# One ScalarE table set for logarithm and exponential, and every table load written by name

## The diff under test

Every function of ScalarE that needs a table calls `table(name)`, which writes a load when the set differs from the one loaded last. Ln and Exp both take `natural_log_exp_and_others`, Gelu takes `gelu_and_others`, Silu `silu_and_others`. A load written by hand replaces the compiler's. The order of the calls and their waits stay as they are. The calls not shown are of the same kind: `ROOT_SET` in every function with Ln or Exp, `GELU_SET` with Gelu, `SILU_SET` with Silu, at the start of the function or, in `ffn_task`, ahead of the ACTIVATE.

```diff
+GELU_SET, SILU_SET, ROOT_SET = "gelu_and_others", "silu_and_others", "natural_log_exp_and_others"
...
         @block.scalar
         def _(act):
+            loaded = None
+
+            def table(name):
+
+                nonlocal loaded
+                if loaded != name:
+                    act.preload_act_table_set(name)
+                    loaded = name
+
...
             def l0_std(b, c):
+                table(ROOT_SET)
                 act.wait_ge(li_var.sem, li_var.at(b, c + 1))
                 root = lin_bank(b, c)
                 act.activation(root, root, ACT.Ln, bias=eps[:]).then_inc(li_ln.sem, 1)
...
                     act.wait_ge(h_f.sem, h_f.at(b, k - 1))
+                    table(SILU_SET)
                     act.activation(sa[:, m % 2], bank[:, 0], ACT.Silu, scale=col("w1_s", m))\
                         .then_inc(silu_a.sem, 1)
...
                         act.wait_ge(g1_lo.sem, g1_lo.at(b, k - 1))
+                    table(GELU_SET)
                     act.activation(tf[:, m % 2], first_square[m], ACT.Gelu, scale=s_g1[:, m:m + 1])\
                         .then_inc(g1_f.sem, 1)
...
             def softplus(b, c):
+                table(ROOT_SET)
 
                 act.wait_ge(z_done.sem, z_done.at(b, KD * (c + 1)))
...
             def decay(b, k):
+                table(ROOT_SET)
                 c, n = divmod(k, NS)
...
             def expert_silu(b, r):
+                table(SILU_SET)
                 act.wait_ge(gmin_done.sem, gmin_done.at(b, r + 1))
```

## What the kernel has to compute

```python
xn = _layernorm(x)                                   # Ln, Exp
s = attn0(xn)        # two wavelet levels, elu(h) + 1 (Exp), layer_norm (Ln, Exp)
h = silu(tlin(xn, w1, w1_s)) * tlin(xn, w2, w2_s)    # Silu
h = gelu(tlin(h, h1, h1_s)); h = gelu(tlin(h, h2, h2_s))   # Gelu
x = x + s * silu(tlin(h, w3, w3_s))                  # Silu

xn = _layernorm(x); xn1 = layernorm(xn, ln1_g, ln1_b)      # Ln, Exp
delta = softplus(xn1 @ Wd.T + bd)                    # Exp, Ln
h = exp(delta * A) * h + delta * B * xn1             # Exp; the scan over 1024 positions, 16 states
normed = layernorm(ssm_out, ln2_g, ln2_b)            # Ln, Exp
s = gelu(normed @ W1.T + b1) @ W2.T + b2 + ssm_out   # Gelu
nf = xn * rsqrt(mean(xn ** 2) + eps)                 # Ln, Exp
w = softmax(top2(nf @ gate))                         # Exp
act = g * sigmoid(ALPHA * g) * (lin + 1)             # Silu, 8 experts
x = x + s * silu(xn + experts(act) @ w)              # Silu
```

## Where the time went without the edit

| | |
|---|---|
| median of 3 runs | 1728.51 us (1723.22 to 1730.93) |
| span of the profiled execution | 1725.3 us |
| TensorE busy | 1420.9 us (82%) |
| VectorE busy | 1403.6 us (81%) |
| ScalarE busy | 1118.5 us (65%) |
| GpSimd busy | 984.5 us (57%) |
| table loads on ScalarE, all lines together | 239, at 1283 ns each |

### Profiler output for the unedited kernel

How to read it: one execution, slowest core, us unless ns; L and a number is a source line. 1 busy time by engine, 2 the same in 40 slices (tenths; PEclk the granted TensorE clock), 3 DMA queues, 4 the chain that set the end, 5 groups by cost and what they waited for, 6 DMA issues and landing times. The chain is left out here.

```text
span 1725.3 us, 16460 instructions
## 1 busy us (share of the span) xinstructions
PE 1420.9 (82%) x5229; PEld 622.9 (36%) x5296; DVE 1403.6 (81%) x1736; ACT 1118.5 (65%) x1563; POOL 984.5 (57%) x616
## 2 busy tenths in 40 slices
PE   4989989898998879898998789888998763555787
PEld 1444434434443334443443334443443321111333
DVE  2673369999789979999889979989879978999964
ACT  3626678868537768868537768878546854565664
POOL 2143155766208975766307975766406964786675
PEclk8999999999999999999999999999999975686989
DMA  8001000000101000000100100000100300000000
GB/s 191 16 0 61 1 13 1 14 11 1 74 13 37 25 25 1 0 25 0 74 13 20 42 25 1 1 25 1 74 13 0 135 25 0 1 0 1 0 13 13
DMA packets 12600, 42.43 MB, mean 25 GB/s; under 512 B 1866, under 2 KB 1890, under 8 KB 10466
## 3 DMA queue, kind: packets, MB, share of 16 engines
q1 hardware_dynamic: 11698, 35.08, 5.6%
q0 software_dynamic: 816, 6.30, 1.7%
HBM read 38.23 MB, written 4.19 MB: 25 GB/s over the span
## 5 line engine op out<-in xcount | busy, mean ns | idle before, releaser
L772 POOL TENSOR_TENSOR gx<-gx,sy 128x1024 f32<-128x1024 f32 x120 | 293.6, 2447 | 51.3 <-DVE sy L2217 45.0
L795 POOL TENSOR_TENSOR gate<-gate,lin 128x512 f32<-128x512 f32 x120 | 153.0, 1289 | 257.5 <-DVE lin L2337 246.7
L1473 PE MATMUL psf<-g1p,h2w 128*128 128x512 f16 x768 | 178.4, 381 | 2.3 <-ACT tf L965 1.6
L2184 DVE TENSOR_TENSOR psu<-so,psu 128x1024 f32<-128x1024 f32 x128 | 156.7, 1224 | 20.6 <-PE psu L1597 10.6
L1085 ACT ACTIVATE da<-delta,aneg 128x512 f32<-128x512 f32 x256 | 163.9, 712 | 8.0 <-DVE st L2201 7.3
L750 POOL TENSOR_TENSOR g2p<-tf,g2p 128x512 fp32r<-128x512 f32 x64 | 93.8, 1473 | 117.2 <-ACT g2p L988 116.8
L2201 DVE TENSOR_TENSOR_SCAN st<-da,carry,psu 128x512 f32<-128x512 f32 x128 | 156.8, 1267 | 1.8
L2201 DVE TENSOR_TENSOR_SCAN st<-da,psu 128x512 f32<-128x512 f32 x128 | 149.1, 1207 | 1.5
L800 POOL TENSOR_TENSOR ap<-gate,ap 128x512 f16<-128x512 f32 x116 | 143.9, 1258 | 4.4 <-ACT ap L1186 3.7
L2217 DVE TENSOR_TENSOR sy<-st,psu 128x1024 f32<-128x1024 f32 x94 | 114.5, 1218 | 7.9 <-issue 3.5
L1473 PE MATMUL psf<-hp,h1w 128*128 128x512 f16 x512 | 117.4, 379 | 4.3 <-ACT tf L957 4.1
(11 more groups left out here) (395 smaller groups left out, 3383.7 us busy)
## 6 DMA issues: line engine op xcount, KB each, us to landing
mw<-in_mlp_w SPq DMA_DIRECT2D x3, 2048.0 KB, 8.2
xn<-in_x SPq DMA_DIRECT2D x8, 512.0 KB, 5.9
wf<-in_wf SPq DMA_DIRECT2D x4, 1024.0 KB, 4.7
xr<-in_x SPq DMA_DIRECT2D x8, 512.0 KB, 3.9
x<-gx SPq DMA_DIRECT2D x8, 512.0 KB, 3.8
out<-outc SPq DMA_DIRECT2D x8, 512.0 KB, 3.1
mw<-in_mlp_w SPq DMA_DIRECT2D x3, 1024.0 KB, 10.2
h1w<-in_h POOLq DMA_DIRECT2D x1, 2048.0 KB, 13.2
```

Of the source, the lines that this page charges most:

```text
L772: pool.tensor_tensor(out, chunk(gx, c), sy[:, n % 2], ALU.add).then_inc(y_acc.sem, 1)
L795: pool.tensor_tensor(gate[:, r % NG], gate[:, r % NG], lin_at(b, r)[:], ALU.mult)\
L1473: last = pe.matmul(banks[m], w[:, t, cols], src[:, half, t], start=(t == 0 and half == 0), stop=(t == KF - 1 and half == 1))
L2184: dve.tensor_tensor(input_banks(n), chunk(so, c), both(psu[:, row_bank(n)]), ALU.mult)\
```

## Measured

Change in run time: -0.82%.

The changed kernel takes 1717.95 us, as the median of 11 runs (1709.5 to 1721.25), beside 1730.93 us for the kernel before (11 runs, 1723.22 to 1736.7). The two medians lie 13.0 us apart. The ratio, taken over all runs, is 0.9918, with a 95% interval of 0.9899 to 0.9937: 0.8% faster, or 14 us. The profiled executions have spans of 1715.5 and 1725.3 us, 9.8 us apart.

What follows compares the result with a forecast made beforehand. With ScalarE 65%, VectorE 81% and TensorE 82% busy, ScalarE was taken to set the end only in places. Eleven waits gave 14.1 us, losses and other places about cancelling; 13.5 us was taken, giving 1715 us, range 1699 to 1727.

Steps and rivals of the forecast that it cites:

- The time and the count: Whole kernel: about 50 of 239 loads go, 64 us off ScalarE's time; 13.5 us faster, 1715 us.
- The price of a load: Exponential after a logarithm in one small step: its table load takes 1.283 us, delayed by no more than about 0.1 us.
- Most is not on the path: Scan stage and beside the experts: VectorE or GpSimd is full, so a shorter ScalarE only waits longer; most of 64 us.
- one load for each of 11 waits of VectorE, 14.1 us: Input, expert and feed-forward norms: each VectorE wait for a root's exponential gives back one load, 11 x 1.283 = 14.1 us.
- what is lost to the next engine: After the 11 waits: some of the 14.1 us is lost to the engine that is full next; no separate size.
- what other places add: A few more places, the opening's packed root steps among them, add about as much as is lost; no separate size.
- Six of the 11 waits: Three VectorE waits for the expert norm and three for the feed-forward norm, one load each, 7.7 us.
- the loads ahead of Silu and Gelu as unchanged: Loads between Silu, Gelu and the root steps stay; no gain was counted for them.
- the way to a slower kernel: Shifted meetings of TensorE and GpSimd with VectorE, or a lower granted clock, cost over 14 us: 1738 us; slower, chance 0.06.
- the 6.4 us of five whole loads: Input norm: three and two VectorE waits, each giving back one whole load, 6.4 us.

## Afterwards

### Why the prediction held, and which of its steps did not

**The main cause.** Ln and Exp of one root no longer have a table load between them, and this counts in the roots of the input norm, the feed-forward norm and the expert norm; in the others it was worth nothing that could be measured. Merging the sets while every other load kept its place gave a ratio of 0.9916, as much as the whole change (0.9918). With 21 loads put back between Ln and Exp of the input norm, the feed-forward norm and the expert norm, the kernel took 1730.1 us (0.9982) instead of 1718.0. With the 24 others put back, in the wavelet norm, the head's norm and softplus, it took 1716.9 us (0.9905). Where "at equal clock" is said below, it is the level of a kernel at a mean granted clock of 0.940, from 90 runs of all kernels fitted with one common slope (1.04 us for each 0.001 of clock); the kernel before has 1728.7 us there and the changed one 1716.9, so 11.8 us of the gain are left. Merging alone gives 9.9 of them, the 21 loads put back cost 7.4, and the 24 others nothing (1716.3 us), each to about 1 us.

**The time and the count: right.** The forecast was 1715 us (13.5 us faster), from about 50 loads gone and 64 us off ScalarE, most of it off the path. Measured: 1717.95 us, 49 loads, 61.6 us. The price of a load was right, too. Timeline of ScalarE in the kernel before, the feed-forward norm's root in the second turn (start, us, instruction):

```profile
783.08 1.28 ACT L1116 ACT_TABLE_LOAD   x1
784.38 0.66 ACT L1116 ACTIVATE psy<-psy,eps 128x512 f32<-128x512 f32 x1
785.06 1.28 ACT L1118 ACT_TABLE_LOAD   x1
786.35 0.58 ACT L1118 ACTIVATE psy<-psy 128x512 f32<-128x512 f32 x1
```

The same root after:

```profile
779.01 1.28 ACT L911 ACT_TABLE_LOAD   x1
780.31 0.66 ACT L1137 ACTIVATE psy<-psy,eps 128x512 f32<-128x512 f32 x1
781.00 0.58 ACT L1139 ACTIVATE psy<-psy 128x512 f32<-128x512 f32 x1
```

From the start of Ln to the start of Exp it is 1.97 us before and 0.69 us after: the load's 1.28 us and nothing more. The Trainium skill ("ScalarE: Activation LUTs", What ACT_TABLE_LOAD costs) puts a switch at 1.283 us for the load and about 1.38 us for a drain, 2.66 us in all. The load agrees; the second part does not appear here, where 1.28 us is all that went, and the measurement decides. The Trainium skill ("ScalarE: Activation LUTs", Rules for kernel authors) advises to use the set that holds both functions, one load instead of two, and 239 loads turned into 190 agree.

**"Most is not on the path": right.** The closing part lost eight loads (46 to 38 behind the first gate below) and not a tenth of a microsecond. Timeline of ScalarE before, the last three gates of the experts:

```profile
1409.10 1.06 ACT L1193 ACTIVATE gate<-sum 128x1024 f32<-128x1024 bf16 x1 [2.41 <-DVE sum L2346]
...
1584.33 1.06 ACT L1193 ACTIVATE gate<-sum 128x1024 f32<-128x1024 bf16 x1
...
1715.58 1.06 ACT L1193 ACTIVATE gate<-sum 128x1024 f32<-128x1024 bf16 x1 [4.67 <-DVE sum L2346]
```

The same gates after:

```profile
1399.31 1.06 ACT L1220 ACTIVATE gate<-sum 128x1024 f32<-128x1024 bf16 x1 [2.45 <-DVE sum L2374]
...
1574.54 1.06 ACT L1220 ACTIVATE gate<-sum 128x1024 f32<-128x1024 bf16 x1
...
1705.81 1.06 ACT L1220 ACTIVATE gate<-sum 128x1024 f32<-128x1024 bf16 x1 [4.68 <-DVE sum L2374]
```

Between them lie 175.23 and 131.25 us before, 175.23 and 131.27 us after. The 9.8 us between the two traces are all there at the first of these gates (1409.10 to 1399.31).

**The step that failed: one load for each of 11 waits of VectorE, 14.1 us.** The forecast gave one load of 1.283 us back at each place where VectorE waited longer than that for the root of a norm, and let what is lost to the next engine and what other places add cancel out. Its sum came out near the result, but not from those places, and that is in part luck. Six of the 11 waits, for the expert norm and the feed-forward norm (7.7 us of the sum), gave nothing where they stand. VectorE's waits in the stretch 850 to 884 us of the kernel before (total us, times, longest us):

```profile
DVE nrm L2231 <- ACT psf L1135: 3.2, 1, 3.2
DVE xrms L2245 <- ACT rsm L1169: 3.1, 1, 3.1
DVE lg L2273 <- PE psu L1680: 2.4, 1, 2.4
...
```

The same stretch after, 846 to 880 us:

```profile
DVE lg L2301 <- PE psu L1708: 5.6, 1, 5.6
DVE nrm L2259 <- ACT psf L1157: 1.5, 1, 1.5
DVE xrms L2273 <- ACT rsm L1193: 1.4, 1, 1.4
...
```

The three waits add up to 8.7 us before and 8.5 after. What the two roots release sooner is spent a few instructions later, where VectorE waits for TensorE's logits. Over the whole run the waits for these two roots fell by 9.7 us, and the wait for the logits rose by 9.4. TensorE does not bring the logits sooner, because in its fixed order they stand behind matmuls that keep it busy all the time. Timeline of TensorE before:

```profile
856.73 3.60 PE L1658 MATMUL psu<-hff,wf 128*128 128x512 f32 x8
...
869.62 0.20 PE L1679 MATMUL psu<-wgate,nf 128*128 128x8 bf16 x2
```

The same matmuls after:

```profile
851.65 3.60 PE L1686 MATMUL psu<-hff,wf 128*128 128x512 f32 x8
...
864.55 0.19 PE L1707 MATMUL psu<-wgate,nf 128*128 128x8 bf16 x2
```

From the first of these matmuls to the logits it is 12.89 us before and 12.90 after. The forecast asked whether a wait was longer than a load, and not what VectorE waits for next. The few more places that were to add as much as is lost did not show either: the 24 loads outside these three norms cost nothing when put back.

**What it missed: the feed-forward root counts somewhere else.** When its inner load is gone, ScalarE copies a row for GpSimd sooner, GpSimd starts its next sums sooner, and a product of VectorE meets less of them. Timeline of the kernel with 13 inner loads back (those between Ln and Exp of the feed-forward norm and of the expert norm), second turn:

```profile
789.44 0.58 ACT L1115 ACTIVATE c_row<-psu 128x512 f32<-128x512 f32 x1
...
790.15 2.36 POOL L760 TENSOR_TENSOR sy<-st,c_row 128x1024 f32<-128x1024 f32 x1 [3.07 <-issue]
...
792.59 4.87 POOL L773 TENSOR_TENSOR gx<-gx,sy 128x1024 f32<-128x1024 f32 x2
...
795.75 2.86 DVE L2020 SCALAR_TENSOR_TENSOR g1p<-tf,g1p 128x512 f16<-128x512 f32 x2
```

The changed kernel there:

```profile
787.85 0.58 ACT L1115 ACTIVATE c_row<-psu 128x512 f32<-128x512 f32 x1
...
788.56 2.35 POOL L760 TENSOR_TENSOR sy<-st,c_row 128x1024 f32<-128x1024 f32 x1 [1.80 <-DVE st L2229]
...
790.99 4.87 POOL L773 TENSOR_TENSOR gx<-gx,sy 128x1024 f32<-128x1024 f32 x2
...
795.43 1.57 DVE L2017 SCALAR_TENSOR_TENSOR g1p<-tf,g1p 128x512 f16<-128x512 f32 x2
```

The two products take 2.86 us while GpSimd's sums run on beside them (792.59 to 797.46), and 1.57 us when those end at 795.86. That is 1.29 us. In both cases the pair ends 1.14 or 1.15 us after the end of the sums. In all three turns of all eight traces the same pair takes 2.85 to 2.88 us where the inner loads are in place, and 1.57 to 1.60 us where they are gone. Three turns make 3.9 us; with these 13 loads back the kernel was 3.0 +- 0.9 us slower at equal clock. In its trace VectorE falls 1.28, 3.7 and 1.26 us further behind the changed kernel in the three turns, from the product behind this norm to its next wait for a mean, which TensorE forms; in the second turn two waits for TensorE are 2.4 us longer besides. The Trainium skill ("GPSIMD Engine Reference", Specifications) says that GpSimd shares its SBUF interfaces with VectorE, with contention for VectorE's instructions that read two tensors from SBUF; these products read two, and the trace agrees.

**What it missed: the places of the loads.** The forecast took the loads ahead of Silu and Gelu as unchanged. Their number is; their places are not. Ahead of the first block's gate the compiler's load waited for the accumulated scan, and the one by name does not. ScalarE and VectorE before, second turn:

```profile
737.20 1.28 ACT L995 ACT_TABLE_LOAD   x1 [2.45 <-POOL so L772]
...
740.37 0.75 DVE L1985 SCALAR_TENSOR_TENSOR tf<-psf,s_h,sa 128x512 f32<-128x512 f32 x1 [2.05 <-ACT sa L945]
```

The same after; GpSimd's last sum of the scan ends at 734.30, behind the start of the load:

```profile
733.14 1.28 ACT L911 ACT_TABLE_LOAD   x1
...
736.61 0.75 DVE L2013 SCALAR_TENSOR_TENSOR tf<-psf,s_h,sa 128x512 f32<-128x512 f32 x1 [0.90 <-ACT sa L957]
```

VectorE's product behind that gate waits 0.90 us instead of 2.05 or 2.06, in each of three turns. With the places alone changed and all 239 loads kept, the kernel was 4.1 us faster at equal clock. Merging alone gives 9.9 us, the places alone 4.1, both together 11.8; the sum of the parts is 2.2 us more, which lies within the errors, so it is not shown whether the two parts add.

**Named only as the way to a slower kernel: the granted clock.** It moved, mostly for the better: the median of the runs is 0.940 after the change and 0.937 before. By the common slope of all runs that is some 3 us of the 14. The two traces have 0.938 and 0.940. How it reaches the end is seen where VectorE waits for a mean, which TensorE forms as a matmul (`meanw` in the lines). The kernel before, timeline behind TensorE's wait of 2.46 us for GpSimd:

```profile
1229.01 3.56 PE L1363 MATMUL psf<-so,meanw 128*128 128x512 f32 x4
...
1232.61 1.22 DVE L2226 TENSOR_TENSOR nrm<-so,psf 128x1024 f32<-128x1024 f32 x1 [4.48 <-PE psf L1363]
```

The kernel after, behind the same wait, there 2.45 us long:

```profile
1221.14 1.88 PE L1391 MATMUL psf<-so,meanw 128*128 128x512 f32 x4
...
1223.06 1.22 DVE L2254 TENSOR_TENSOR nrm<-so,psf 128x1024 f32<-128x1024 f32 x1 [2.79 <-PE psf L1391]
```

The stretch before (busy us of PE, PEld, DVE, ACT and POOL, then the granted clock and DMA):

```profile
1227.00:1233.50 6.50, 5.51 (x11) 2.78 (x12) 2.02 (x2) 3.35 (x4) 0.84 (x1) 0.74 0.92 347
```

The stretch after:

```profile
1217.50:1224.00 6.50, 4.05 (x12) 2.18 (x12) 3.71 (x3) 3.82 (x4) 2.48 (x2) 1.00 0.70 252
```

Before, the mean granted clock is 0.74, so TensorE was at 1.2 GHz for about half of the stretch; after, it is 1.00. This one place gives 1.69 us of the 9.8 between the two traces. The other two turns have a slow mean in both traces, with waits of 4.23 to 4.41 us, and in the opening it is the other way: a mean of squares takes 1.98 us before and 3.68 after, at a granted clock of 0.54. With the 13 inner loads back, the wait in the three turns was 2.79, 2.79 and 4.38 us, where the changed kernel has 4.41, 4.36 and 2.79. Why the clock falls in one run and not in the next stays open. With the input norm's loads back its median was 0.936, but with all loads back and new places 0.9415 (four runs), so the loads alone do not decide it.

**The input norm: right in kind, less in size.** VectorE's three waits for it in the opening fell from 8.2 to 5.1, from 4.6 to 3.3 and from 4.4 to 1.7 us, and the two in the turns, 1.4 and 2.3 us long, are gone. Not all of the first is the load between Ln and Exp: with the sets merged and the loads at their old places that wait was still 7.6 us. With its 8 loads back the kernel took 1724.2 us (0.9951); at equal clock that is 3.0 us, less than the 6.4 us of five whole loads. In its trace the product behind the root comes 1.3 and 2.3 us later in the two turns, against the changed kernel, and 1.1 and 1.4 of that are made up before the next input norm.

### What to carry to other kernels

A shorter wait is worth only what the next wait of the same engine leaves of it; follow the engine to the next place where it depends on a third one before a saving is counted (here 3.2 + 3.1 + 2.4 us became 1.5 + 1.4 + 5.6). When loads or other preparations are written by hand, compare each place with the old one, wait by wait, since a change of place is a second change. Where runs of one kernel scatter with the granted clock, compare kernels at equal clock, too, before a few microseconds are explained, and say that the kernel may have moved the clock itself.

### What was not expected of the hardware

A table load between two functions cost 1.28 us and nothing beside it, in the start-to-start times above. The same VectorE product of 128x512 took 0.69 us in one place and 2.50 us in another, beside a GpSimd sum, and the change moved it both ways. In the first half of the scan it lost. VectorE before; GpSimd's sums run beside the second product, from 688.92 on:

```profile
685.95 0.69 DVE L1989 SCALAR_TENSOR_TENSOR g1p<-tf,g1p 128x512 f16<-128x512 f32 x1
...
690.05 1.79 DVE L1989 SCALAR_TENSOR_TENSOR g1p<-tf,g1p 128x512 f16<-128x512 f32 x1
```

VectorE after; a GpSimd sum runs beside the first product, from 682.75 to 685.09:

```profile
683.13 2.50 DVE L2017 SCALAR_TENSOR_TENSOR g1p<-tf,g1p 128x512 f16<-128x512 f32 x1
...
689.05 0.68 DVE L2017 SCALAR_TENSOR_TENSOR g1p<-tf,g1p 128x512 f16<-128x512 f32 x1
```

The pair takes 2.48 us before and 3.18 us after, so 0.7 us of the gain went back there in this turn.
